# A graph layer kernel: tiles of 125 edges on 125 partitions in place of 128

## The chip, the cores and the metric

The kernel runs on one core of a Trainium2 chip. The metric is the device time of one execution in microseconds. The kernel before takes 1641.72 us, the median of two runs (1639.5 and 1643.93).

## The reference

A graph of 100,000 nodes with 48 features and 25,000 edges goes through two layers. The edges are sorted by destination.

```python
edge_index = jnp.stack([src, dst])
h = jnp.maximum(_layernorm(x, axis=-1), 0.0)
x = x + _L0_gnn_ref(h, L0_gnn_w, L0_gnn_b, src, dst, edge_weight)
    # relu(segment_sum(adj_vals[:, None] * (h @ w)[edge_src], edge_dst) + b)
h = jnp.maximum(_layernorm(x, axis=-1), 0.0)
x = x + _L1_gnn_ref(h, edge_index, edge_attr_32, L1_gnn_W1, L1_gnn_b1, L1_gnn_W2, L1_gnn_b2)
    # tmp = concat([h[dst], h[src], edge_attr]); msg = relu(tmp @ W1 + b1) @ W2 + b2
    # segment_sum(msg, dst)
return x
```

## The kernel before

The 25,000 edges are cut into tiles of P = 128, one edge on a partition, and four tiles (GT) form a group of GE = 512 edges. That makes NG = 49 groups, 196 tiles and 25,088 edges, of which 88 are padding that points to a spare row. The nodes are laid out over the 128 partitions apart from this, in ROWS = 784 rows each; a table in HBM holds for each node its x and the sum of layer 1, 96 numbers.

**Layer 1.** For each group SP loads the edge's indices (`idx`), the destinations of all its edges on every partition (`dst_row`, or in the first 20 groups one line `dst_line` that Pool spreads with a partition broadcast, L293) and the weights. Pool then issues one indirect DMA a tile that gathers 128 rows of x (`gather1`, L284). VectorE and ScalarE normalise them, VectorE compares destinations (L376), TensorE sums the edges of a group that share a destination (`node_sums`, L615) and multiplies by the weights (`product`, L623). ScalarE stages the totals and their row numbers (`stage`, L517 and L518), and Pool adds them to the table with one indirect DMA a tile that accumulates (`add`, L307). ScalarE's queue meanwhile fills the table: it begins the sums with the bias and copies x in pieces of 14 rows.

**Layer 2.** Each tile needs two gathers, from the table, for source and destination. SP loads `idx`, `dst_row` and the edge attributes (`cat`) and, in the first 28 groups, chunks of the table's rows, which VectorE turns into the begun output and ScalarE's queue stores. After that Pool adds the group totals to the output, again four indirect DMAs a group.

**Order on Pool.** `run_layer` writes it out. In layer 1 Pool issues the gathers of 24 groups, then for each further group two halves of the gathers (2 DMAs) with a group of adds (4 DMAs) behind each, and near the end one group of adds per group of gathers; four groups of adds remain for the end. In layer 2 the gathers of 32 groups (8 DMAs each) come first, then three groups of adds per group of gathers (2, 2 and 4 gathers between them), then one for one, then four groups of adds. Two waits matter: `add` waits until every add before has landed, because two adds may touch one row,

```python
pool.wait_ge(layer.staged, g + 1)
wait(pool, layer.added, g * (16 * GT))
```

and a gather waits for the loads of its slot (four slots of buffers, so that SP's loads run four groups ahead).

The change touches the constants, the shapes of buffers, and with them every instruction of an edge tile.

Of the kernel before, what the change touches and what calls it, by code (L numbers as in the profile page):

```python
# [22 lines left out]

N, D, E = 100000, 48, 25000
DE, HID = 32, 128
P = 128
GT = 4
GE = GT * P
NG = -(-E // GE)
# [4 lines left out]

ONE1, ONE2 = ((ahead * beside - LAG) // (beside - 1) for ahead, beside in ((AHEAD1, BESIDE1), (AHEAD2, BESIDE2)))
CHUNK = 28
ROWS = -(-N // (P * CHUNK)) * CHUNK
NPAD = ROWS * P
SPARE = GE
TABLE = NPAD + SPARE  # L40
NC = ROWS // CHUNK
# [7 lines left out]
def gnn_kernel(nc, x, ids, dst_rows, ew, ea, w, b, w1, b1, w2, b2, out):  # L49
# [8 lines left out]
    table = nc.dram_tensor("table", (TABLE, 2 * D), f32, kind="Internal").ap()  # L58
    table_parts = table.rearrange("n (k d) -> (n k) d", k=2)

    x_v = x.rearrange("(p r) d -> p r d", p=P)
    table_halves = table[0:NPAD, :].rearrange("(p r) (k d) -> p r k d", p=P, k=2)
    table_v = table[0:NPAD, :].rearrange("(p r) d -> p (r d)", p=P)
    table_spare = table[NPAD:TABLE, :].rearrange("(p r) d -> p (r d)", p=P)
    out_v = out[0:NPAD, :].rearrange("(p r) d -> p (r d)", p=P)
    out_spare = out[NPAD:TABLE, :].rearrange("(p r) d -> p (r d)", p=P)

    with ExitStack() as ctx:  # L68
# [12 lines left out]
        spare_i = sb("spare_i", [P, GT], i32)  # L81
        spare = sb("spare", [P, GT])
        w_sb = sb("w_sb", [D + 1, D + 1])
        w1_sb = sb("w1_sb", [P, HID])
        w2_sb = sb("w2_sb", [HID, D])
        b1_sb = sb("b1_sb", [1, HID])
        ones = sb("ones", [1, P])
        b_sb = sb("b_sb", [P, D])
        b2_sb = sb("b2_sb", [P, D])
        eps = sb("eps", [P, 1])  # L90

# [17 lines left out]
        sq = sb("sq", [P, SLOTS, 2 * GT, D])  # L109
        var = sb("var", [P, SLOTS, 2 * GT])  # L110
        std = sb("std", [P, SLOTS, 2 * GT])
        sumT = sb("sumT", [P, 2, GE])

        row = sb("row", [P, SLOTS * max(BESIDE1, BESIDE2), GT], i32)
        tot = sb("tot", [P, SLOTS * max(BESIDE1, BESIDE2), GT * D])
# [11 lines left out]
        rstd = sb("rstd", [P, 2 * GT])  # L127
        scale = sb("scale", [P, GT])
        bias2 = sb("bias2", [P, SLOTS, GT, D])
        catT = sb("catT", [P, GE])  # L130
        hid = sb("hid", [P, GT, HID])

        node_rows = sb("node_rows", [P, SLOTS, CHUNK, 2, D])
        x_rows = sb("x_rows", [P, SLOTS, CHUNK, D])

        bias_rows = node_rows[:, 0, :, :, :].rearrange("p r k d -> p (r k) d")[:, 0:PART, :]
        zero = node_rows[:, 1, :, :, :].rearrange("p r k d -> p (r k d)")[:, 0:SPARE // P * 2 * D]

        def bank(name):
            return ctx.enter_context(nc.psum_tensor(name, [P, GE], f32))  # L140

        ps_sum = [bank(f"ps_sum{s}") for s in range(2)]
        ps_out = [bank(f"ps_out{s}") for s in range(2)]
# [71 lines left out]

        @block.sync
        def _(sp):
            sp.dma_start(b_sb[:, :], b.partition_broadcast(P)).then_inc(bias_loaded, 16)

            def load1(g, s, n, for_spread=True):  # L220
                wait(sp, one.h_ready, g - SLOTS + 1)
                sp.dma_start(idx[:, s, :], ids[:, bass.ts(g, 2 * GT)]).then_inc(one.loaded[s], 16)
                if for_spread:
                    sp.dma_start(dst_line[:, s, :], dst_rows[bass.ts(g, GE)].rearrange("(a n) -> a n", a=1)).then_inc(one.loaded[s], 16)
                else:
                    sp.dma_start(dst_row[:, s, :], dst_rows[bass.ts(g, GE)].partition_broadcast(P)).then_inc(one.loaded[s], 16)
                sp.dma_start(weight[:, s, :], ew[:, bass.ts(g, GT)]).then_inc(one.loaded[s], 16)

            for g in range(SLOTS):
                load1(g, g, 0)  # L230
            sp.dma_start(b2_sb[:, :], b2.partition_broadcast(P)).then_inc(consts_loaded, 16)
            sp.dma_start(w1_sb[:, :], w1).then_inc(consts_loaded, 16)
            sp.dma_start(w2_sb[:, :], w2).then_inc(consts_loaded, 16)
            sp.dma_start(b1_sb[:, :], b1.rearrange("(a n) -> a n", a=1)).then_inc(consts_loaded, 16)
            sp.wait_ge(masks_ready, 1)
            sp.dma_start(w_sb[0:D, 0:D], w).then_inc(w_loaded, 16)
            steps(sp, SLOTS, FILLS, load1)
            steps(sp, FILLS, NG, lambda g, s, n: load1(g, s, n, False))

            def load2(g, s, n):  # L240
                wait(sp, two.h_ready, g - SLOTS + 1)
                wait(sp, transposed, g - SLOTS + 1)
                sp.dma_start(idx[:, s, :], ids[:, bass.ts(g, 2 * GT)]).then_inc(two.loaded[s], 16)
                sp.dma_start(dst_row[:, s, :], dst_rows[bass.ts(g, GE)].partition_broadcast(P)).then_inc(two.loaded[s], 16)
                sp.dma_start(cat[:, s, :, 2 * D:], ea[:, bass.ts(g, GT), :]).then_inc(two.loaded[s], 16)

            def load_rows(c, s, n):
                wait(sp, out_ready, c - SLOTS + 1)
                sp.dma_start(node_rows[:, s, :, :, :].rearrange("p r k d -> p (r k d)"),
                             table_v[:, bass.ts(c, CHUNK * 2 * D)]).then_inc(rows_loaded[s], 16)  # L250

            def load2_rows(g, s, n):
                load2(g, s, n)
                load_rows(g, s, n)

            sp.wait_ge(one.h_ready, NG)
            for g in range(SLOTS):
                load2(g, g, 0)
            sp.wait_ge(x_copied, 16 * PARTS)
            sp.wait_ge(one.added, 16 * GT * NG)  # L260
            for g in range(SLOTS):
                load_rows(g, g, 0)
            steps(sp, SLOTS, NC, load2_rows)
            steps(sp, NC, NG, load2)
            sp.wait_ge(two.added, 16 * GT * NG)
            for s in range(SLOTS):
                sp.wait_ge(out_stored[s], 16 * len(range(s, NC, SLOTS)))
            sp.wait_ge(spare_stored, 32)
# [76 lines left out]
        def _(dve):  # L345
# [4 lines left out]
            nc.vector.memset(zero, 0.0).then_inc(zero_ready, 1)  # L350
            dve.wait_ge(bias_loaded, 16)

            nc.vector.tensor_copy(bias_rows, b_sb[:, :].unsqueeze(1).broadcast_to([P, PART, D])).then_inc(bias_filled, 1)
            dve.wait_ge(spare_ready, 1)
            nc.vector.tensor_copy(spare[:, :], spare_i[:, :]).then_inc(consts_set, 1)
            dve.wait_ge(consts_set, 5)
# [72 lines left out]
            def total2(g, s, passed):  # L429

                passed(nc.vector.tensor_tensor(bias2[:, s, :, :], b2_sb[:, :].unsqueeze(1).broadcast_to([P, GT, D]),
                                             over_features(count_all[:, bass.ts(g, GT)]), ALU.mult))
                dve.wait_ge(two.product, g + 1)
                nc.vector.tensor_tensor(tot_all[:, bass.ts(g, GT * D)], ps_out[s % 2][:, 0:GT * D],
                                        bias2[:, s, :, :].rearrange("p t d -> p (t d)"), ALU.add).then_inc(two.tot_ready, 1)

            STEPS2 = 5
# [47 lines left out]
        def _(act):  # L485
# [14 lines left out]
            def sums(layer, g, s, height):  # L500
                act.wait_ge(layer.summed, g + 1)
                wait(act, layer.product, g - 1)
                nc.scalar.activation(sumT[0:height, s % 2, :], ps_sum[s % 2][0:height, :], ACT.Copy).then_inc(layer.sumT_ready, 1)  # L503

            def total1(g, s):
                act.wait_ge(one.product, g + 1)
                product = ps_out[s % 2][:, 0:GT * (D + 1)].rearrange("p (t d) -> p t d", t=GT)
                nc.scalar.activation(count_all[:, bass.ts(g, GT)], product[:, :, D], ACT.Copy)
                nc.scalar.activation(tot_all[:, bass.ts(g, GT * D)].rearrange("p (t d) -> p t d", t=GT), product[:, :, 0:D],
                                     ACT.Copy).then_inc(one.tot_ready, 1)  # L510
# [63 lines left out]
            def group2(g, s, n, with_rows, with_first, with_more, with_one):  # L574
                square(two, g, s, 2 * GT)
                root(two, g, s, 2 * GT)
                act.wait_ge(transposed, g + 1)
                nc.scalar.activation(catT[:, :], ps_catT[:, :], ACT.Copy).then_inc(catT_ready, 1)  # L578
                if begun(g):
                    sums(two, g - 1, (s - 1) % SLOTS, P)  # L580
                act.wait_ge(hidden, g + 1)
                nc.scalar.activation(hid[:, :, :].rearrange("p t d -> p (t d)"), ps_hid[:, :], ACT.Relu).then_inc(hid_ready, 1)  # L582
                if with_rows:
                    store_out(g, s, n)
                if with_first:
# [9 lines left out]
                    .then_inc(out_stored[s], 16)  # L595

            phases(act, group2, (0, NC), (AHEAD2 - 4, AHEAD2 - 2), (AHEAD2, ONE2 - 2), (ONE2 - 2, NG))
            sums(two, NG - 1, (NG - 1) % SLOTS, P)
            for k in (NG + 2, NG + 3):
                stage_one(two, row_all, k, k, AHEAD2, BESIDE2)  # L600

# [1 line left out]
        def _(pe):  # L603
# [8 lines left out]
            def node_sums(layer, g, s, left, height):  # L612

                for t in range(GT):
                    last = nc.tensor.matmul(ps_sum[s % 2][0:height, :], left[:, t, :], same[:, s % 2, t, :],  # L615
                                            start=t == 0, stop=t == GT - 1)
                last.then_inc(layer.summed, 1)

            def product(layer, g, s, right, height, width):
                pe.wait_ge(layer.sumT_ready, g + 1)  # L620
                wait(pe, layer.tot_ready, g - 1)
                for t in range(GT):
                    last = nc.tensor.matmul(ps_out[s % 2][:, tile(t, width)], sumT[0:height, s % 2, tile(t)], right,  # L623
                                            start=True, stop=True)
                last.then_inc(layer.product, 1)

# [9 lines left out]
            def group2(g, s, n):  # L636
# [3 lines left out]
                last.then_inc(transposed, 1)  # L640
                pe.wait_ge(catT_ready, g + 1)
                for t in range(GT):
                    nc.tensor.matmul(ps_hid[:, tile(t)], catT[:, tile(t)], w1_sb[:, :], start=True, stop=False)  # L643
                    last = nc.tensor.matmul(ps_hid[:, tile(t)], ones[:, :], b1_sb[:, :], start=False, stop=True)  # L644
                last.then_inc(hidden, 1)
                if begun(g):
                    product(two, g - 1, (s - 1) % SLOTS, w2_sb[:, :], HID, D)
                pe.wait_ge(hid_ready, g + 1)
                node_sums(two, g, s, hid, P)

            steps(pe, 0, NG, group2)
            product(two, NG - 1, (NG - 1) % SLOTS, w2_sb[:, :], HID, D)
# [35 lines left out]
```

## Time and profile before

| | |
|---|---|
| median of 2 runs | 1641.72 us (1639.5 to 1643.93) |
| span of the profiled execution | 1638.2 us |
| PE busy | 880.6 us (54%) |
| VectorE busy | 558.0 us (34%) |
| ScalarE busy | 299.1 us (18%) |
| Pool busy | 1278.9 us (78%), 1010 instructions |

Busy time counts what an engine executes. Pool's indirect DMA instructions count as busy while Pool prepares the transfer; the transfer itself then runs on the 16 DMA engines. The idle time ahead of an instruction is shown with what ended it, "issue" where the profile shows no wait.

### The profile page before, as it was taken

The page shows a single profiled execution, that of the slowest core. Times are in us where ns is not written, and L with a number is a line of the kernel's source. Part 1 is how long each engine was busy: PE and PEld are TensorE (multiplying, and loading weights), DVE is VectorE, ACT ScalarE, POOL GpSimd, SP SyncE. Part 2 cuts the span into 40 slices and gives each one's busy share as a digit, 9 for nine tenths or more (in the row PEclk, how much of TensorE's full clock was granted, in tenths as well). Part 3 has the DMA queues.
Part 4 walks back from the last instruction along what each step waited for, and adds up shares of the span by engine and source line. Part 5 has one row for each costly group of instructions (what it writes and reads, how often), then busy time and mean ns, then how long its engine had stood idle before and what let it go on. Part 6 is the DMA issues. An engine that isn't in the chain of part 4 may idle for free. (4 is left out here: it accounts for less than half of the span.)

```text
span 1638.2 us, 12913 instructions
## 1 busy us (share of the span) xinstructions
PE 880.6 (54%) x2548; PEld 453.1 (28%) x2548; DVE 558.0 (34%) x1948; ACT 299.1 (18%) x982; POOL 1278.9 (78%) x1010
## 2 busy tenths in 40 slices
PE   2888433333333244229999999965333543345472
PEld 0333111111111011115555555533222322223241
DVE  3788312222222223135565655521112111121220
ACT  1445211111111112102222222211001110011010
POOL 5887777888887778677777777788888888888875
PEclk9989766666566567558778777775655566555565
DMA  3999644444444355467777775332222322232222
GB/s 65 188 178 168 85 61 61 61 61 61 61 61 61 43 78 65 59 223 230 250 253 238 256 243 170 100 47 28 29 31 27 37 29 27 30 32 32 24 25 10
DMA packets 345094, 155.05 MB, mean 95 GB/s; under 512 B 318101, under 2 KB 321622, under 8 KB 341482
## 3 DMA queue, kind: packets, MB, share of 16 engines
q0 software_dynamic: 75264, 33.78, 19.7%
q10 hardware_dynamic: 206816, 58.11, 16.5%
q1 hardware_dynamic: 62986, 62.91, 13.5%
q14 instruction: 25, 0.20, 0.0%
q8 instruction: 3, 0.05, 0.0%
HBM read 106.24 MB, written 67.73 MB: 106 GB/s over the span
## 5 line engine op out<-in xcount | busy, mean ns | idle before, releaser
L284 POOL DMA_INDIRECT raw<-table,idx x392 | 428.2, 1092 | 121.8 <-issue 111.3
L615 PE MATMUL ps_sum<-same,wh 128*49 128x512 f32 x392 | 245.8, 785 | 373.2 <-DVE wh L418 373.2
L307 POOL DMA_INDIRECT table<-tot,row x196 | 311.7, 1590 | 90.8 <-issue 74.1
L307 POOL DMA_INDIRECT out_rows<-tot,row x196 | 314.0, 1602 | 68.0 <-issue 67.4
L615 PE MATMUL ps_sum<-same,hid 128*128 128x512 f32 x392 | 271.5, 856 | 0.7 <-ACT hid L582 0.7
L284 POOL DMA_INDIRECT raw<-in_x,idx x196 | 207.1, 1057 | 57.4 <-issue 50.3
L445 DVE SCALAR_TENSOR_TENSOR x<-raw 128x384 f32<-128x384 f32 x49 | 27.4, 560 | 605.9 <-DMA raw<-table,idx 605.9
L639 PE MATMUL ps_catT<-ident,cat 128*128 128x128 f32 x196 | 38.2, 328 | 319.9 <-DVE cat L461 319.5
L615 PEld LDWEIGHTS ps_sum<-same,wh 128*49 128x49 f32 x392 | 58.3, 161 | 521.3 <-DVE wh L418 350.6
L493 ACT ACTIVATE sq<-xc 128x192 f32<-128x192 f32 (+1 forms) x98 | 43.3, 441 | 729.5 <-DVE xc L384 729.2
L376 DVE TENSOR_SCALAR same<-dst_row,dst_col 128x512 f32<-128x512 int32 x392 | 170.8, 496 | 4.9 <-POOL dst_row L293 4.9
L615 PEld LDWEIGHTS ps_sum<-same,hid 128*128 128x128 f32 x392 | 107.2, 288 | 128.1 <-issue 127.1
L380 DVE TENSOR_REDUCE total<-raw 128x4 f32<-128x192 f32 x49 | 17.2, 352 | 359.5 <-DMA raw<-in_x,idx 359.5
L643 PE MATMUL ps_hid<-w_sb,catT 128*128 128x128 f32 x392 | 117.4, 389 | 33.6 <-ACT catT L578 33.6
L623 PE MATMUL ps_out<-w_sb,sumT 49*128 49x49 f32 (+1 forms) x784 | 134.0, 323 | 2.1 <-ACT sumT L503 2.1
L623 PEld LDWEIGHTS ps_out<-w_sb,sumT 49*128 49x128 f32 (+1 forms) x784 | 120.2, 233 | 52.8 <-issue 41.8
L639 PEld LDWEIGHTS ps_catT<-ident,cat 128*128 128x128 f32 x196 | 27.2, 165 | 352.4 <-DVE cat L461 340.5
L644 PE MATMUL ps_hid<-b_sb,ones 1*128 1x128 f32 x392 | 118.4, 390 | 0.0
L643 PEld LDWEIGHTS ps_hid<-w_sb,catT 128*128 128x128 f32 x392 | 72.6, 232 | 71.2 <-ACT catT L578 48.0
L644 PEld LDWEIGHTS ps_hid<-b_sb,ones 1*128 1x128 f32 x392 | 72.9, 231 | 31.1 <-issue 15.9
L503 ACT ACTIVATE sumT<-ps_sum 49x512 f32<-49x512 f32 (+1 forms) x98 | 57.9, 591 | 77.8 <-issue 67.7
L541 ACT ACTIVATE scalar_scratch<-same 128x128 bf16<-128x128 f32 x147 | 59.4, 406 | 53.2 <-DVE same L376 53.1
(53 smaller groups left out, 632.6 us busy)
## 6 DMA issues: line engine op xcount, KB each, us to landing
node_rows<-table SPq DMA_DIRECT2D x28, 1344.0 KB, 7.9
dst_row<-in_dst_rows SPq DMA_DIRECT2D x78, 256.0 KB
table<-node_rows ACTq DMA_DIRECT2D x56, 336.0 KB
table<-in_x ACTq DMA_DIRECT2D x56, 336.0 KB
out_rows<-x_rows ACTq DMA_DIRECT2D x28, 672.0 KB, 7.0
raw<-table,idx POOLq DMA_INDIRECT x392, 3.4
raw<-in_x,idx POOLq DMA_INDIRECT x196
table<-tot,row POOLq DMA_INDIRECT x196, 3.2
```

Source lines behind the costliest of these rows:

```text
L284: pool.indirect_dma_start(to, None, source, bass.IndirectOffsetOnAxis(ap=idx[:, s, column:column + 1], axis=0), bounds_check=NPAD - 1, oob ...
L307: pool.indirect_dma_start(to, bass.IndirectOffsetOnAxis(ap=row[:, o, t:t + 1], axis=0), tot[:, o, t * D:(t + 1) * D], None, compute_op=ALU ...
L376: last = nc.vector.tensor_scalar(same[:, s % 2, t, :], dst_row[:, s, :], dst_col[:, s, t:t + 1], None, ALU.is_equal)
L445: passed(own, nc.vector.scalar_tensor_tensor(out=x1[:, s, :, :], in0=parts[:, :, D:2 * D], scalar=0.0, in1=parts[:, :, 0:D], op0=ALU.max, ...
L493: nc.scalar.activation(sq[:, s, 0:count, :], xc[:, s, 0:count, :], ACT.Square).then_inc(layer.squared, 1)
L503: nc.scalar.activation(sumT[0:height, s % 2, :], ps_sum[s % 2][0:height, :], ACT.Copy).then_inc(layer.sumT_ready, 1)
L541: nc.scalar.activation(scalar_scratch[:, t * (t - 1) // 2 * P:t * (t + 1) // 2 * P], same[:, s % 2, t, 0:t * P], ACT.Copy, accum_out=n_til ...
L615: last = nc.tensor.matmul(ps_sum[s % 2][0:height, :], left[:, t, :], same[:, s % 2, t, :], start=t == 0, stop=t == GT - 1)
L623: last = nc.tensor.matmul(ps_out[s % 2][:, tile(t, width)], sumT[0:height, s % 2, tile(t)], right, start=True, stop=True)
L639: last = nc.tensor.transpose(ps_catT[:, tile(t)], cat[:, s, t, :], ident[:, :])
L643: nc.tensor.matmul(ps_hid[:, tile(t)], catT[:, tile(t)], w1_sb[:, :], start=True, stop=False)
L644: last = nc.tensor.matmul(ps_hid[:, tile(t)], ones[:, :], b1_sb[:, :], start=False, stop=True)
```

## The change

P becomes 125, so that a group has 500 edges, NG becomes 50 and there are 200 tiles and no padded edge. A new constant PN = 128 keeps the node layout (table, output, node chunks, bias rows) on 128 partitions. Buffers whose partitions are features keep their height (HID = 128, or 2·D + DE = 128), and PSUM banks keep 512 columns, of which the group uses 500.

```diff
-P = 128
+P = 125
+PN = 128
 GT = 4
 GE = GT * P
 NG = -(-E // GE)
@@
-ROWS = -(-N // (P * CHUNK)) * CHUNK
-NPAD = ROWS * P
+ROWS = -(-N // (PN * CHUNK)) * CHUNK
+NPAD = ROWS * PN
@@
-        sumT = sb("sumT", [P, 2, GE])
+        sumT = sb("sumT", [HID, 2, GE])
@@
-            return ctx.enter_context(nc.psum_tensor(name, [P, GE], f32))
+            return ctx.enter_context(nc.psum_tensor(name, [PN, GT * HID], f32))
@@
-                nc.scalar.activation(sumT[0:height, s % 2, :], ps_sum[s % 2][0:height, :], ACT.Copy).then_inc(layer.sumT_ready, 1)
+                nc.scalar.activation(sumT[0:height, s % 2, :], ps_sum[s % 2][0:height, 0:GE], ACT.Copy).then_inc(layer.sumT_ready, 1)
@@
-                    last = nc.tensor.matmul(ps_out[s % 2][:, tile(t, width)], sumT[0:height, s % 2, tile(t)], right,
+                    last = nc.tensor.matmul(ps_out[s % 2][0:P, tile(t, width)], sumT[0:height, s % 2, tile(t)], right,
@@
-                node_sums(two, g, s, hid, P)
+                node_sums(two, g, s, hid, HID)
```

The waits stay as they are; the loops run to 50. On Pool, the end of layer 1 stood so before: behind the loop, four gathers (L284) and four adds (L307) for each of the last groups, and then the adds that remain, 4 + 16 in one row.

```order
L196 COMPARE_AND_BRANCH
L284 DMA raw<-in_x,idx 128x48 x4
L307 DMA table<-tot,row 201728x48 x4
L284 DMA raw<-in_x,idx 128x48 x4
L307 DMA table<-tot,row 201728x48 x4
L284 DMA raw<-in_x,idx 128x48 x4
L307 DMA table<-tot,row 201728x48 x4
L284 DMA raw<-in_x,idx 128x48 x4
L307 DMA table<-tot,row 201728x48 x4
L284 DMA raw<-in_x,idx 128x48 x4
L307 DMA table<-tot,row 201728x48 x20
```

The same place of Pool in the changed kernel (its lines are one higher there):

```order
L197 COMPARE_AND_BRANCH
L285 DMA raw<-in_x,idx 125x48 x4
L308 DMA table<-tot,row 201704x48 x4
L285 DMA raw<-in_x,idx 125x48 x4
L308 DMA table<-tot,row 201704x48 x4
L285 DMA raw<-in_x,idx 125x48 x4
L308 DMA table<-tot,row 201704x48 x4
L285 DMA raw<-in_x,idx 125x48 x4
L308 DMA table<-tot,row 201704x48 x4
L285 DMA raw<-in_x,idx 125x48 x4
L308 DMA table<-tot,row 201704x48 x4
L285 DMA raw<-in_x,idx 125x48 x4
L308 DMA table<-tot,row 201704x48 x20
```

One more pair of four gathers and four adds stands there, and each gather has 125 rows; nothing changes its place. The end of layer 2 on Pool stood so before, behind the last three-adds turn:

```order
L284 DMA raw<-table,idx 128x96 x8
L307 DMA out_rows<-tot,row 100864x48 x4
L284 DMA raw<-table,idx 128x96 x8
L307 DMA out_rows<-tot,row 100864x48 x4
L284 DMA raw<-table,idx 128x96 x8
L307 DMA out_rows<-tot,row 100864x48 x20
```

and in the changed kernel it reads:

```order
L285 DMA raw<-table,idx 125x96 x8
L308 DMA out_rows<-tot,row 100852x48 x4
L285 DMA raw<-table,idx 125x96 x8
L308 DMA out_rows<-tot,row 100852x48 x4
L285 DMA raw<-table,idx 125x96 x8
L308 DMA out_rows<-tot,row 100852x48 x4
L285 DMA raw<-table,idx 125x96 x8
L308 DMA out_rows<-tot,row 100852x48 x20
```

Here a group of eight gathers and four adds has been added in the same way.

## Rows read from the trace of the kernel before

**Rows 1.** The page's head and part 2: busy tenths in 40 slices of the span.

```profile
span 1638.2 us, 12913 instructions
POOL 5887777888887778677777777788888888888875
DMA  3999644444444355467777775332222322232222
```

**Rows 2.** Groups by line on POOL: count | busy us, mean ns | idle before, releasers.

```profile
L284 POOL DMA_INDIRECT raw<-table,idx x392 | 428.2, 1092 | 121.8 <-issue 111.3 <-DMA out_rows<-tot,row 6.7 <-DMA table<-tot,row 2.5
L307 POOL DMA_INDIRECT out_rows<-tot,row x196 | 314.0, 1602 | 68.0 <-issue 67.4 <-ACT tot L518 0.6
L307 POOL DMA_INDIRECT table<-tot,row x196 | 311.7, 1590 | 90.8 <-issue 74.1 <-DMA table<-tot,row 16.7
L284 POOL DMA_INDIRECT raw<-in_x,idx x196 | 207.1, 1057 | 57.4 <-issue 50.3 <-DMA table<-tot,row 4.9 <-DMA weight<-in_ew 1.9
```

**Rows 3.** Timeline of POOL, layer 2: last adds of a group, gathers, next adds.

```profile
1176.94 1.55 POOL L307 DMA_INDIRECT out_rows<-tot,row  x1 [0.30 <-issue]
1178.80 1.07 POOL L284 DMA_INDIRECT raw<-table,idx  x1 [0.30 <-issue]
1180.17 1.04 POOL L284 DMA_INDIRECT raw<-table,idx  x1 [0.31 <-issue]
1181.52 1.63 POOL L307 DMA_INDIRECT out_rows<-tot,row  x1 [0.30 <-issue]
```

**Rows 4.** Timeline of POOL, end of layer 2: nothing between two groups of adds.

```profile
1592.19 1.55 POOL L307 DMA_INDIRECT out_rows<-tot,row  x1 [0.30 <-issue]
1596.01 1.55 POOL L307 DMA_INDIRECT out_rows<-tot,row  x1 [2.27 <-issue]
```

**Rows 5.** Timeline of layer 1: loads and copies issued where an add waits.

```profile
314.75 0.60 ACTq L533 DMA_DIRECT2D table<-in_x  x1
...
315.52 0.33 SPq L226 DMA_DIRECT2D dst_row<-in_dst_rows  x1
...
317.19 1.04 POOL L284 DMA_INDIRECT raw<-in_x,idx  x1 [0.31 <-issue]
...
319.14 1.62 POOL L307 DMA_INDIRECT table<-tot,row  x1 [0.91 <-DMA table<-tot,row]
```

**Rows 6.** DMA queues in 164:660 (layer 1 with adds): packets, MB, share of 16 engines.

```profile
q10 hardware_dynamic: 94190, 17.93, 20.9%
q1 hardware_dynamic: 10012, 6.19, 6.3%
```

**Rows 7.** DMA queues in 702:1069 (layer 2, gathers alone), and a load's count.

```profile
q1 hardware_dynamic: 28722, 48.64, 41.6%
q0 software_dynamic: 8192, 12.60, 13.9%
q10 hardware_dynamic: 4032, 19.27, 12.9%
dst_row<-in_dst_rows SPq DMA_DIRECT2D x31, 256.0 KB
```

**Rows 8.** DMA queue in 1202.9:1208: one dst_row load and one cat load.

```profile
q1 hardware_dynamic: 816, 0.33, 25.6%
```

**Rows 9.** DMA queue and its issues in 1593:1640: adds alone.

```profile
q0 software_dynamic: 2472, 0.42, 19.9%
out_rows<-tot,row POOLq DMA_INDIRECT x17, 3.1
```

**Rows 10.** The page's part 3: the indirect DMAs' queue over the whole span.

```profile
q0 software_dynamic: 75264, 33.78, 19.7%
```

**Rows 11.** The gathers of layer 2 by tile, in 702:1069 and then in 1070:1592.

```profile
L284 POOL DMA_INDIRECT raw<-table,idx x258: 992/997/2377, 702.3 to 1068.8; - x129
...
L284 POOL DMA_INDIRECT raw<-table,idx x134: 992/1042/1080, 1077.9 to 1584.7; - x134
```

**Rows 12.** TensorE and VectorE against Pool: all engines in 702:1069.

```profile
702.00:1069.00 367.00, 322.71 (x1085) 189.85 (x1086) 202.69 (x460) 78.19 (x165) 288.32 (x258) 0.78 0.68 220
```

More of the change, by code:

```diff
@@ L59, in gnn_kernel @@
     table_parts = table.rearrange("n (k d) -> (n k) d", k=2)
-    x_v = x.rearrange("(p r) d -> p r d", p=P)
-    table_halves = table[0:NPAD, :].rearrange("(p r) (k d) -> p r k d", p=P, k=2)
-    table_v = table[0:NPAD, :].rearrange("(p r) d -> p (r d)", p=P)
+    x_v = x.rearrange("(p r) d -> p r d", p=PN)
+    table_halves = table[0:NPAD, :].rearrange("(p r) (k d) -> p r k d", p=PN, k=2)
+    table_v = table[0:NPAD, :].rearrange("(p r) d -> p (r d)", p=PN)
     table_spare = table[NPAD:TABLE, :].rearrange("(p r) d -> p (r d)", p=P)
-    out_v = out[0:NPAD, :].rearrange("(p r) d -> p (r d)", p=P)
+    out_v = out[0:NPAD, :].rearrange("(p r) d -> p (r d)", p=PN)
     out_spare = out[NPAD:TABLE, :].rearrange("(p r) d -> p (r d)", p=P)
@@ L83, in gnn_kernel @@
         w_sb = sb("w_sb", [D + 1, D + 1])
-        w1_sb = sb("w1_sb", [P, HID])
+        w1_sb = sb("w1_sb", [2 * D + DE, HID])
         w2_sb = sb("w2_sb", [HID, D])
@@ L87, in gnn_kernel @@
         ones = sb("ones", [1, P])
-        b_sb = sb("b_sb", [P, D])
+        b_sb = sb("b_sb", [PN, D])
         b2_sb = sb("b2_sb", [P, D])
@@ L129, in gnn_kernel @@
         bias2 = sb("bias2", [P, SLOTS, GT, D])
-        catT = sb("catT", [P, GE])
+        catT = sb("catT", [2 * D + DE, GE])
         hid = sb("hid", [P, GT, HID])
-        node_rows = sb("node_rows", [P, SLOTS, CHUNK, 2, D])
-        x_rows = sb("x_rows", [P, SLOTS, CHUNK, D])
+        node_rows = sb("node_rows", [PN, SLOTS, CHUNK, 2, D])
+        x_rows = sb("x_rows", [PN, SLOTS, CHUNK, D])
         bias_rows = node_rows[:, 0, :, :, :].rearrange("p r k d -> p (r k) d")[:, 0:PART, :]
-        zero = node_rows[:, 1, :, :, :].rearrange("p r k d -> p (r k d)")[:, 0:SPARE // P * 2 * D]
+        zero = node_rows[0:P, 1, :, :, :].rearrange("p r k d -> p (r k d)")[:, 0:SPARE // P * 2 * D]
         def bank(name):
-            return ctx.enter_context(nc.psum_tensor(name, [P, GE], f32))
+            return ctx.enter_context(nc.psum_tensor(name, [PN, GT * HID], f32))
         ps_sum = [bank(f"ps_sum{s}") for s in range(2)]
@@ L217, in _ @@
         def _(sp):
-            sp.dma_start(b_sb[:, :], b.partition_broadcast(P)).then_inc(bias_loaded, 16)
+            sp.dma_start(b_sb[:, :], b.partition_broadcast(PN)).then_inc(bias_loaded, 16)
             def load1(g, s, n, for_spread=True):
@@ L351, in _ @@
             dve.wait_ge(bias_loaded, 16)
-            nc.vector.tensor_copy(bias_rows, b_sb[:, :].unsqueeze(1).broadcast_to([P, PART, D])).then_inc(bias_filled, 1)
+            nc.vector.tensor_copy(bias_rows, b_sb[:, :].unsqueeze(1).broadcast_to([PN, PART, D])).then_inc(bias_filled, 1)
             dve.wait_ge(spare_ready, 1)
@@ L433, in total2 @@
                 dve.wait_ge(two.product, g + 1)
-                nc.vector.tensor_tensor(tot_all[:, bass.ts(g, GT * D)], ps_out[s % 2][:, 0:GT * D],
+                nc.vector.tensor_tensor(tot_all[:, bass.ts(g, GT * D)], ps_out[s % 2][0:P, 0:GT * D],
                                         bias2[:, s, :, :].rearrange("p t d -> p (t d)"), ALU.add).then_inc(two.tot_ready, 1)
@@ L502, in sums @@
                 wait(act, layer.product, g - 1)
-                nc.scalar.activation(sumT[0:height, s % 2, :], ps_sum[s % 2][0:height, :], ACT.Copy).then_inc(layer.sumT_ready, 1)
+                nc.scalar.activation(sumT[0:height, s % 2, :], ps_sum[s % 2][0:height, 0:GE], ACT.Copy).then_inc(layer.sumT_ready, 1)
             def total1(g, s):
                 act.wait_ge(one.product, g + 1)
-                product = ps_out[s % 2][:, 0:GT * (D + 1)].rearrange("p (t d) -> p t d", t=GT)
+                product = ps_out[s % 2][0:P, 0:GT * (D + 1)].rearrange("p (t d) -> p t d", t=GT)
                 nc.scalar.activation(count_all[:, bass.ts(g, GT)], product[:, :, D], ACT.Copy)
@@ L577, in group2 @@
                 act.wait_ge(transposed, g + 1)
-                nc.scalar.activation(catT[:, :], ps_catT[:, :], ACT.Copy).then_inc(catT_ready, 1)
+                nc.scalar.activation(catT[:, :], ps_catT[:, 0:GE], ACT.Copy).then_inc(catT_ready, 1)
                 if begun(g):
-                    sums(two, g - 1, (s - 1) % SLOTS, P)
+                    sums(two, g - 1, (s - 1) % SLOTS, HID)
                 act.wait_ge(hidden, g + 1)
-                nc.scalar.activation(hid[:, :, :].rearrange("p t d -> p (t d)"), ps_hid[:, :], ACT.Relu).then_inc(hid_ready, 1)
+                nc.scalar.activation(hid[:, :, :].rearrange("p t d -> p (t d)"), ps_hid[0:P, 0:GT * HID], ACT.Relu).then_inc(hid_ready, 1)
                 if with_rows:
@@ L597, in _ @@
             phases(act, group2, (0, NC), (AHEAD2 - 4, AHEAD2 - 2), (AHEAD2, ONE2 - 2), (ONE2 - 2, NG))
-            sums(two, NG - 1, (NG - 1) % SLOTS, P)
+            sums(two, NG - 1, (NG - 1) % SLOTS, HID)
             for k in (NG + 2, NG + 3):
@@ L614, in node_sums @@
                 for t in range(GT):
-                    last = nc.tensor.matmul(ps_sum[s % 2][0:height, :], left[:, t, :], same[:, s % 2, t, :],
+                    last = nc.tensor.matmul(ps_sum[s % 2][0:height, 0:GE], left[:, t, :], same[:, s % 2, t, :],
                                             start=t == 0, stop=t == GT - 1)
@@ L642, in group2 @@
                 for t in range(GT):
-                    nc.tensor.matmul(ps_hid[:, tile(t)], catT[:, tile(t)], w1_sb[:, :], start=True, stop=False)
-                    last = nc.tensor.matmul(ps_hid[:, tile(t)], ones[:, :], b1_sb[:, :], start=False, stop=True)
+                    nc.tensor.matmul(ps_hid[0:P, tile(t, HID)], catT[:, tile(t)], w1_sb[:, :], start=True, stop=False)
+                    last = nc.tensor.matmul(ps_hid[0:P, tile(t, HID)], ones[:, :], b1_sb[:, :], start=False, stop=True)
                 last.then_inc(hidden, 1)
```

## The prediction

> **What bounds the kernel now.** I read the page's slices first. Pool is the only engine that is busy at 70% or more from end to end, while the DMA engines are full only early and in the middle [rows 1]. The groups by line then say why 70 to 80% is in fact all of Pool's time: its 980 indirect DMAs take 1261 us busy (428.2 + 314.0 + 311.7 + 207.1) and nearly all the idle time ahead of them is "issue" [rows 2]. In the timeline that idle time is a constant 0.30 us ahead of each instruction [rows 3], so it is part of the price of an instruction and no wait: 980 × 0.30 = 294 us. Together 1555 of the span's 1638.2 us. The rest is the start (some 22 us), and real waits on Pool. Those I find by taking 196 × 0.30 = 58.8 from the idle time of the adds of layer 1, 90.8: 32 us [rows 2]. Some 10 us of it are the four pauses of the closing adds, of the kind that layer 2 shows too, 2.27 us where nothing stands between two groups of adds [rows 4]. The other 22 us stand where an add waits for the adds before it while a dst_row load and a copy of x run [rows 5]. TensorE comes nearest otherwise, 322.7 of 367 us where layer 2 only gathers, against Pool's 288.3 plus 258 × 0.30 = 77, which is 366 [rows 12]: Pool is still full there and TensorE 12% below. So a change is worth what it does to the number and the price of Pool's DMAs, and to the landing of the adds.
>
> **What the change does, part by part.**
>
> *Four more tiles.* Each layer has a group more. Layer 1 gets 4 gathers at 1.057 + 0.30 = 1.36 us, 5.4 us, and 4 adds at 1.590 + 0.30 = 1.89 us, 7.6 us. Layer 2 gets 8 gathers at 1.092 + 0.30 = 1.39 us, 11.1 us, and 4 adds at 1.602 + 0.30 = 1.90 us, 7.6 us [rows 2]. Sum 31.7 us, all of it on the path. The order of instructions does not change, so no wait is added by it; the group comes in the one-for-one part, where four or eight gathers cover the landing of the adds.
>
> *Three rows fewer per DMA.* The trace has only DMAs of 128 rows, so what a row costs Pool is bounded from both sides. Lower end: all of the busy time goes with the rows. Then 1261 us fall by 88/25,088 = 0.35%, 4.4 us, only the 20 extra issue times remain, 6.0 us, and the sum is +1.6 in place of +31.7. Upper end of what is plain: a DMA costs what it costs whatever its rows, +31.7. Rows that speak: a gather of table rows (384 bytes) and one of x rows (192 bytes) both go down to 1.0 us, so bytes cost nothing; an add costs 0.5 us more than a gather. The adds issue 144 packets each, since 17 adds show 2472 packets less a few at the window's edge [rows 9]; the whole queue's 75,264 packets [rows 10] are 392 adds × 144 = 56,448 and then 18,816 / 588 = 32 for a gather. So 16 data packets of 8 rows, one for each DMA engine, and 16 that signal. 125 rows over 16 engines still need 8 rows on most of them. I take the upper end, the price fixed: the last row of eight is missing on three engines only.
>
> *The shorter operations.* 500 columns in place of 512 take 2.3% from the matmuls, compares and copies of a group. None of it is on the path; TensorE's margin in layer 2 grows slightly.
>
> *The loads of SP.* 128 rows go evenly on 16 engines, 125 only on five, 25 each; if a load is cut evenly, fewer engines carry more. One dst_row and one cat load take 25.6% of 16 engines for 5.1 us, 20.9 engine-us [rows 8], 1.3 us on each of 16. In layer 1 the 22 us of waits lie where such loads and copies of x collide with the landing adds [rows 5]; SP's queue has 6.3 of the 27.2% that the two queues take there [rows 6], so 5.2 us of the waits are its. I let this part double, +5 us; the ends are 0 (loads spread as today) and +11 (25 rows in place of 8 on an engine, three times the part). In layer 2 the loads of 31 groups are 31 × 20.9 = 648 engine-us, 11% of 16 engines over 367 us. Shares there sum to 41.6 + 13.9 + 12.9 = 68.4% [rows 7]. If five engines had to carry the 11% alone, they would stand at 68.4 − 11 + 35 = 93%, under full, with buffers for four groups ahead: I cost this at nothing. If that cover fails, the gathers there, whose longest take 2.4 us against 1.0 at the median while later ones stay below 1.1 [rows 11], stretch further: their excess today is 288.3 − 258 × 1.04 = 20 us [rows 11, 12], and doubled it would be +20.
>
> The Trainium skill speaks against this change. Its page "Trainium Kernel Development and Optimization" (Best Practices) says to tile always to 128 partitions. Its page "DMA: Bandwidth & Descriptors" (Why a DMA increments its semaphore by 16 and not by 1) says that a DMA runs on the largest number of engines up to 16 that divides its slowest dimension, with exceptions for some direct copies from Pool: 125 rows would go on 5 engines, and the trace has no such row count to agree or disagree. By that rule for SP's loads only, the sum is the one I take; by it for the indirect DMAs too, the landing rival below.
>
> *Sum.* 1638.2 + 31.7 + 5 = 1674.9 us of span. The median of the runs lies 3.5 us above the profiled span, so 1678 us, 2.2% slower.
>
> **The rivals.**
>
> *Rows have a price (not slower).* Mechanism: Pool writes a descriptor per row, and its price is in the rows. Then +1.6 + 5 gives 1638.2 + 6.6 + 3.5 = 1648 us; half of the price in rows gives 1663. It decides against slower when more than about an eighth of the busy price is in the rows, with the 5 us of loads (the limit is 1674.6, 4 us below my sum, and the rows could save 30). For it: an add with 112 packets more costs 0.5 us more. Against it: packets are not rows, and eight rows per engine remain.
>
> *The adds land later.* Mechanism: an add's 144 packets take 19.9% of 16 engines over 47 us for 17 adds, 8.8 engine-us each [rows 9]: 0.55 us on 16 engines, 1.76 us on five, +1.2 us. After a group's last add the next group starts 2.27 us later where nothing covers it [rows 4], and 3.03 us later behind two gathers (1178.49 to 1181.52) [rows 3]: 0.75 us of slack at best, about 0.65 as the closing pauses go up to 2.4. Of the 1.2 us, 0.55 would show at 68 places with two gathers between adds (40 groups of adds in layer 1, 28 in layer 2), 37 us; in the 20 turns of layer 1 one of the two waits already and takes the full 1.2, 13 us more; and 1.2 at each of nine closing pauses, 11 us. That is +61: 1739 us. For it: the shape of the rows. Against it: nothing in these rows shows fewer than 16 engines for an indirect DMA.
>
> *Pool's preparation gets dearer.* Mechanism: if descriptors are written 16 at a time, one per engine, and the split becomes uneven, there are more turns. From rows: +0.1 us on each of 1000 DMAs is +100, and at the price of the add's extra 0.5 us for every DMA it is +500. It shows from about 0.1 us: 1780 to 2180 us. No row speaks for it beyond the difference between gather and add.
>
> *Fewer packets, cheaper DMAs (faster).* If Pool's price goes with packets, 0.5 us for 112 of them or 4.5 ns each, and a gather on five engines writes 5 + 5 in place of 32, that is −0.1 us on 600 gathers: −60 us, 1618. To be faster by 2% it would have to be more than that, with no later landing.
>
> **How the numbers follow.** About 2% is what can be told from no change here: 1609 and 1674.6 us are the limits. Chances: my forecast (1665 to 1700) 0.45; rows have a price (1640 to 1665) 0.17; later landing (1700 to 1790) 0.20; dearer preparation (above 1790) 0.12; cheaper DMAs (below 1640) 0.06. The range 1640 to 1790 leaves 0.18 out. Faster 0.05; same 0.17 + 0.01 + a third of my own case, 0.15, together 0.33; slower the rest, 0.62. The forecast's own range is 1665 to 1700.
>
> **What would show it.** In the changed profile: 400 gathers of the table and 200 of the other three kinds, with means 1.09, 1.06, 1.59 and 1.60 us. Means lower by 2% would show the first rival; a packet count of the indirect queue that is not about 144 per add and 32 per gather, with closing pauses of 3.5 us in place of 2.3, the second; gathers well above 1.1 us or adds well above 1.6 the third, well below 1.0 the fourth. The waits of layer 1's adds beyond 0.30 us each should stay near 32 us plus 5, and the slices of layer 2's gather stage should not lengthen beyond one part in fifty. The prediction is wrong above all if the DMA engines that carry an indirect DMA change in number, since then both its landing and its preparation have prices that no row of this trace has.

## The result and the profile after

| | before | after |
|---|---|---|
| median | 1641.72 us (1639.5 to 1643.93, 2 runs) | 2020.48 us (2016.09 to 2024.87, 2 runs) |
| span of the profiled execution | 1638.2 us | 2023.1 us |
| Pool busy | 1278.9 us | 1618.3 us |

The change makes the kernel 1.230 times as slow (95% interval 1.222 to 1.238). The prediction was 1678 us with a range of 1640 to 1790, and the time lies far above the range.

The page of the changed kernel: head, slices of Pool and DMA, and the queue of the indirect DMAs (packets, MB, share of 16 engines). A packet is one piece that a DMA engine moves.

```profile
span 2023.1 us, 13127 instructions
...
POOL 6888777877777888678888888888888888888886
...
DMA  4886333323333334447766674222222222222211
...
q0 software_dynamic: 201600, 35.20, 17.3%
```

Against [rows 1] Pool bounds the kernel as before. The queue moves 35.20 MB, hardly more than the 33.78 of [rows 10], but in 201,600 packets in place of 75,264. The groups by line on Pool, where they answer to [rows 2]:

```profile
L285 POOL DMA_INDIRECT raw<-table,idx x400 | 538.2, 1345 | 124.9 <-issue 122.7 <-DMA out_rows<-tot,row 1.8 <-DMA cat<-in_ea 0.3
L308 POOL DMA_INDIRECT out_rows<-tot,row x200 | 401.6, 2008 | 78.2 <-issue 76.1 <-DMA out_rows<-tot,row 2.0
L308 POOL DMA_INDIRECT table<-tot,row x200 | 398.6, 1993 | 124.7 <-issue 77.0 <-DMA table<-tot,row 47.8
L285 POOL DMA_INDIRECT raw<-in_x,idx x200 | 262.5, 1312 | 59.1 <-issue 55.9 <-DMA table<-tot,row 2.1 <-DMA weight<-in_ew 0.8
```

There are the 20 more DMAs, but each of the 1000 has also become dearer: gathers from 1057 to 1312 and from 1092 to 1345 ns, adds from 1590 to 1993 and from 1602 to 2008 ns. Busy time of these groups rises from 1261.0 to 1600.9 us, 340 us; idle time ahead of them from 338.0 to 386.9, 49 us. Together 389 us, where the span grows by 385; of the 340 us 26 are the 20 more DMAs at the old prices. In the idle time of layer 1's adds the share put down to their own landing rises from 16.7 to 47.8 us. Seven eighths of the 389 us are time in which Pool prepares DMAs.

The end of layer 2 in the timeline (Pool), which answers to [rows 4], and the queue over that stretch, 1976:2022, which answers to [rows 9]:

```profile
1971.18 1.96 POOL L308 DMA_INDIRECT out_rows<-tot,row  x1 [0.30 <-issue]
1976.01 1.98 POOL L308 DMA_INDIRECT out_rows<-tot,row  x1 [2.87 <-issue]
```

```profile
q0 software_dynamic: 6656, 0.42, 18.6%
...
out_rows<-tot,row POOLq DMA_INDIRECT x16, 3.9
```

16 adds make 6656 packets, 416 each. An add of 128 rows makes 144 = 16 × 8 + 16 (8 rows and one signal on each engine). 416 is 16 × 25 + 16: all 16 engines now get 25 packets and a signal, although 125 rows fill only five of them with 25. The sizes in the trace say the same: of the 416 packets 125 have 192 bytes, one row each, 275 have 8 bytes and 16 have 4. In [rows 9]'s stretch of adds alone the trace before has up to 30 packets of 192 bytes under way at once, and in this one there are up to 10: near two for each of 16 engines, and two for each of five. The closing pauses grow from 2.3 or 2.4 to 2.8 or 2.9 us, and the time to landing from 3.1 to 3.9.

The dearer add is Pool's own work and no wait for a full queue: the add at 1976.01 starts when all adds before it have landed, and takes 1.98 us where the one ahead of it took 1.96.

### The profile page after: what moved, and what is told of

It is laid out like the page before. It is cut to its first block and busy times, and to the rows that moved or that the text cites. A ratio compares the mean times of both kernels' runs of the same rounds, so it can differ in the third digit from the quotient of the medians.

```text
span 2023.1 us, 13127 instructions
## 1 busy us (share of the span) xinstructions
PE 928.7 (46%) x2600; PEld 481.8 (24%) x2600; DVE 581.4 (29%) x1987; ACT 303.2 (15%) x1002; POOL 1618.3 (80%) x1030
## 3 DMA queue, kind: packets, MB, share of 16 engines
q0 software_dynamic: 201600, 35.20, 17.3%
## 5 line engine op out<-in xcount | busy, mean ns | idle before, releaser
L285 POOL DMA_INDIRECT raw<-table,idx x400 | 538.2, 1345 | 124.9 <-issue 122.7
L308 POOL DMA_INDIRECT table<-tot,row x200 | 398.6, 1993 | 124.7 <-issue 77.0
L616 PE MATMUL ps_sum<-same,wh 125*49 125x500 f32 x400 | 254.2, 796 | 527.0 <-DVE wh L419 527.0
L308 POOL DMA_INDIRECT out_rows<-tot,row x200 | 401.6, 2008 | 78.2 <-issue 76.1
L285 POOL DMA_INDIRECT raw<-in_x,idx x200 | 262.5, 1312 | 59.1 <-issue 55.9
L616 PE MATMUL ps_sum<-same,hid 125*128 125x500 f32 x400 | 278.3, 863 | 0.7 <-ACT hid L583 0.7
L377 DVE TENSOR_SCALAR same<-dst_row,dst_col 125x500 f32<-125x500 int32 x400 | 190.3, 537 | 4.3 <-POOL dst_row L294 4.3
L644 PE MATMUL ps_hid<-w_sb,catT 128*125 128x128 f32 x400 | 130.3, 419 | 33.8 <-ACT catT L579 33.8
L616 PEld LDWEIGHTS ps_sum<-same,hid 125*128 125x128 f32 x400 | 112.6, 296 | 129.5 <-issue 128.5
L624 PE MATMUL ps_out<-w_sb,sumT 49*125 49x49 f32 (+1 forms) x800 | 137.2, 324 | 2.6 <-ACT sumT L504 2.6
L624 PEld LDWEIGHTS ps_out<-w_sb,sumT 49*125 49x125 f32 (+1 forms) x800 | 123.4, 236 | 54.1 <-issue 44.6
L645 PE MATMUL ps_hid<-b_sb,ones 1*125 1x128 f32 x400 | 130.4, 417 | 0.0
```

The costliest lines, as they stand in the source:

```text
L285: pool.indirect_dma_start(to, None, source, bass.IndirectOffsetOnAxis(ap=idx[:, s, column:column + 1], axis=0), bounds_check=NPAD - 1, oob ...
L308: pool.indirect_dma_start(to, bass.IndirectOffsetOnAxis(ap=row[:, o, t:t + 1], axis=0), tot[:, o, t * D:(t + 1) * D], None, compute_op=ALU ...
L377: last = nc.vector.tensor_scalar(same[:, s % 2, t, :], dst_row[:, s, :], dst_col[:, s, t:t + 1], None, ALU.is_equal)
L616: last = nc.tensor.matmul(ps_sum[s % 2][0:height, 0:GE], left[:, t, :], same[:, s % 2, t, :], start=t == 0, stop=t == GT - 1)
L624: last = nc.tensor.matmul(ps_out[s % 2][0:P, tile(t, width)], sumT[0:height, s % 2, tile(t)], right, start=True, stop=True)
L644: nc.tensor.matmul(ps_hid[0:P, tile(t, HID)], catT[:, tile(t)], w1_sb[:, :], start=True, stop=False)
```

## The experiments

My theory after this: an indirect DMA runs its rows on the largest number of engines up to 16 that divides the row count, all 16 get as many packets as the fullest one, and Pool pays for each such turn (a turn is one row of the fullest engine, with what the others get beside it). Rivals: a fixed surcharge for any count that is no multiple of 16; or SP's loads, now also on fewer engines, slow everything by contention.

### One more group, nothing else: groups50

```diff
-NG = -(-E // GE)
+NG = 50
```

> 128 rows as before, but 50 groups of 512 edges, the last one all padding. Both theories: only the 12 gathers and 8 adds more, at 1.36 and 1.39, 1.89 and 1.90 us, 31.7 us, so 1673 us. If the number of groups carries more than that (a wait of the one-for-one part), it is above 1685.

Measured 1677.59 us (4 runs), with 1644.13 for the kernel before on that chip: ratio 1.020 (1.016 to 1.025), +33 us (26 to 41 by that interval). The term for the four more tiles, 31.7, fits. Its gathers are the measure for p126 below:

```profile
L284 POOL DMA_INDIRECT raw<-table,idx x400 | 435.6, 1089 | 124.2 <-issue 113.1 <-DMA out_rows<-tot,row 7.3 <-DMA table<-tot,row 2.6
...
L284 POOL DMA_INDIRECT raw<-in_x,idx x200 | 209.7, 1048 | 58.6 <-issue 52.1 <-DMA table<-tot,row 4.6 <-DMA weight<-in_ew 1.5
```

### Three rows back into each indirect DMA: dma128

The tiles keep 125 edges, and everything else of the change stays. The staging buffers `row` and `tot` get 128 partitions like the buffers in the diff; their partitions 125 to 127 are set once, to rows of the spare part and to zeros. `idx` is loaded on 128 partitions for it, with zeros in the last three, so these gather row 0.

```diff
-        idx = sb("idx", [P, SLOTS, 2 * GT], i32)
-        raw1 = sb("raw1", [P, SLOTS, GT, D])
-        raw2 = sb("raw2", [P, SLOTS, GT, 2, 2 * D])
+        idx = sb("idx", [PN, SLOTS, 2 * GT], i32)
+        raw1 = sb("raw1", [PN, SLOTS, GT, D])
+        raw2 = sb("raw2", [PN, SLOTS, GT, 2, 2 * D])
...
-            nc.gpsimd.iota(spare_i[:, :], pattern=[[P, GT]], base=NPAD, channel_multiplier=1).then_inc(spare_ready, 1)
+            nc.gpsimd.iota(spare_i[:, :], pattern=[[PN, GT]], base=NPAD, channel_multiplier=1).then_inc(spare_ready, 1)
```

> The changed kernel with its tiles of 125 edges, but each indirect DMA carries 128 rows (three rows more that gather row 0 and add zeros to spare rows); idx is loaded on 128 partitions for it. Theory of turns: all of Pool's price and the adds' landing come back, gathers 1.06 to 1.09 and adds 1.59 to 1.60 us, 1673 us plus what the narrower loads of dst_row, weight and cat cost, 0 to 11. Rival, the loads on fewer engines slow Pool's preparation through contention: it stays well above 1800 us.

Measured 1679.51 us (4 runs), ratio 1.023 (1.018 to 1.027). Pool's groups by line:

```profile
L289 POOL DMA_INDIRECT raw<-table,idx x400 | 437.1, 1093 | 124.2 <-issue 112.8 <-DMA out_rows<-tot,row 7.0 <-DMA table<-tot,row 2.6
L312 POOL DMA_INDIRECT out_rows<-tot,row x200 | 320.5, 1602 | 69.0 <-issue 69.0
L312 POOL DMA_INDIRECT table<-tot,row x200 | 317.6, 1588 | 95.6 <-issue 75.3 <-DMA table<-tot,row 20.3
L289 POOL DMA_INDIRECT raw<-in_x,idx x200 | 212.1, 1060 | 58.9 <-issue 53.2 <-DMA table<-tot,row 4.3 <-DMA weight<-in_ew 1.4
```

All four prices are back at those of [rows 2], and the waits for landing nearly so (20.3 us against 16.7). So 341 of the 379 us go away with the row count of the indirect DMAs. The load of `idx` is wider here as well; that it has no part in this follows from gather125 and add125 below, where all loads stay as before. Carrying three useless rows is far cheaper than leaving them out.

### The loads on 128 partitions as well: dma128_loads128

`weight` and `cat` are changed in the same way.

```diff
-        dst_row = sb("dst_row", [P, SLOTS, GE], i32)
+        dst_row = sb("dst_row", [PN, SLOTS, GE], i32)
...
-                sp.dma_start(dst_row[:, s, :], dst_rows[bass.ts(g, GE)].partition_broadcast(P)).then_inc(two.loaded[s], 16)
+                sp.dma_start(dst_row[:, s, :], dst_rows[bass.ts(g, GE)].partition_broadcast(PN)).then_inc(two.loaded[s], 16)
```

> As dma128, and the loads of dst_row, weight and cat go to 128 partitions too. Against dma128 it shows the loads' part alone: my prediction said 5 us (0 to 11), so 1668 to 1678 us here; the rival that contention of the loads matters says a gain of far more.

Measured 1679.66 us (4 runs) beside 1679.51: no difference, where 1668 to 1678 was expected, and the waits of layer 1's adds do not fall (22.9 us put down to landing, 20.3 in dma128). The contention rival falls. My 5 us for the loads do not show; as the four runs of each kernel spread over 6 to 7 us, a term of that size is not excluded either.

### 126 rows in place of 125: p126

```diff
-P = 125
+P = 126
```

> The changed kernel with 126 rows in place of 125, again 50 groups. Theory of turns: an indirect DMA runs on the largest number of engines up to 16 that divides its rows (126: 14 engines, 9 rows each; 125: 5 engines, 25 each), and Pool pays per row of one engine, 0.015 us for a gather and 0.024 us for an add by before and after (0.255/17 and 0.403/17). Then gathers cost 0.015 and adds 0.024 more than before: +19, with the 32 of the group 1692 us. Rival, a surcharge for every count that is not a multiple of 16: gathers 1.31, adds 1.99 as at 125, some 2020 us.

Measured 1723.38 us (4 runs), ratio 1.048 (1.044 to 1.052). Page and groups of p126:

```profile
q0 software_dynamic: 83200, 34.03, 18.4%
```

```profile
L285 POOL DMA_INDIRECT raw<-table,idx x400 | 469.1, 1173 | 124.2 <-issue 113.7 <-DMA out_rows<-tot,row 7.3 <-DMA table<-tot,row 2.6
L308 POOL DMA_INDIRECT out_rows<-tot,row x200 | 321.0, 1605 | 69.4 <-issue 67.0 <-DMA out_rows<-tot,row 2.4
...
L308 POOL DMA_INDIRECT table<-tot,row x200 | 318.1, 1591 | 100.2 <-issue 79.7 <-DMA table<-tot,row 20.5
L285 POOL DMA_INDIRECT raw<-in_x,idx x200 | 223.5, 1118 | 59.1 <-issue 53.1 <-DMA table<-tot,row 4.9 <-DMA weight<-in_ew 1.1
```

One row more than 125 takes 297 us off, so a fixed surcharge for odd counts is out. Taking 32 packets for each of the 600 gathers leaves 64,000 for 400 adds, 160 each: 16 × 9 + 16, that is nine turns, as 126 rows on 14 engines give. The theory stands, its price list does not, and the time is 31 us above the 1692 expected: adds cost no more than at 128 rows, and gathers 0.07 and 0.08 us more against groups50 (1048 and 1089 ns) where I expected 0.015. That is the 46 us between the two kernels (692.6 − 645.3 = 47 us of gathers).

### Gathers alone and adds alone: gather125, add125

The kernel before with 49 groups and all its loads; in one the gathers, in the other the adds take 125 of the 128 rows (R = 125), so that each leaves out three edges of every tile. The gather kernels also clear `raw1` and `raw2` once at the start.

```diff
-                pool.indirect_dma_start(to, None, source, bass.IndirectOffsetOnAxis(ap=idx[:, s, column:column + 1], axis=0),
+                pool.indirect_dma_start(to[0:R], None, source, bass.IndirectOffsetOnAxis(ap=idx[0:R, s, column:column + 1], axis=0),
```

```diff
-                    pool.indirect_dma_start(to, bass.IndirectOffsetOnAxis(ap=row[:, o, t:t + 1], axis=0),
-                                            tot[:, o, t * D:(t + 1) * D], None, compute_op=ALU.add).then_inc(layer.added, 16)
+                    pool.indirect_dma_start(to, bass.IndirectOffsetOnAxis(ap=row[0:R, o, t:t + 1], axis=0),
+                                            tot[0:R, o, t * D:(t + 1) * D], None, compute_op=ALU.add).then_inc(layer.added, 16)
```

> The kernel before, 49 groups, with every gather cut to 125 rows (the last three edges of each tile are left out of the gathers, so the output is not the reference's). Theory of turns: 588 gathers at +0.25 us, +149, so 1791 us; adds unchanged at 1.59 to 1.60. Rival, contention of the loads: 1642 us, no change.

> The kernel before, 49 groups, with every add cut to 125 rows (three edges of each tile are left out of the sums). Theory of turns: 392 adds at +0.40 us, +158, plus the waits for their landing, which the changed kernel shows at up to 43 us: 1800 to 1843 us; gathers unchanged. Rival, contention: no change.

Measured 1782.75 and 1842.43 us (2 runs each), the kernel before at 1645.95 on that chip: +137 (ratio 1.084, 1.076 to 1.092) and +196 us (1.120, 1.111 to 1.129). Layer 1's adds in gather125, and then the adds of add125 with that kernel's queue from its page:

```profile
L311 POOL DMA_INDIRECT table<-tot,row x196 | 311.8, 1591 | 82.1 <-issue 76.8 <-DMA table<-tot,row 5.4
```

```profile
L309 POOL DMA_INDIRECT out_rows<-tot,row x196 | 397.2, 2027 | 80.5 <-issue 74.8 <-DMA out_rows<-tot,row 3.2 <-ACT tot L520 2.4
L309 POOL DMA_INDIRECT table<-tot,row x196 | 395.3, 2017 | 119.9 <-issue 75.1 <-DMA table<-tot,row 44.3 <-ACT tot L520 0.6
```

```profile
q0 software_dynamic: 181888, 34.42, 17.6%
```

The packets again are 588 × 32 + 392 × 416. The two effects add up: 137 × 600/588 + 196 × 400/392 = 340 us, and with the 33 of the group 373, against 379 measured. For the gathers 149 were expected; the interval of the ratio, 124 to 152 us, holds that. Longer gathers give the adds more time to land, and the idle time ahead of layer 1's adds falls (82.1 us against 90.8). For the adds, preparation takes 167 us more (792.5 busy against 625.7) and the idle time ahead of them 42 us more (200.4 against 158.8), together 208, where the profiled span grows by 203 (1841.1 against 1638.2). The 42 us are the later landing, in size as in the changed kernel.

### The price of a row count: gathersweep, addsweep

Both are the kernel before with a row count that changes from one buffer slot to the next.

```diff
+ROWS_X, ROWS_T = (128, 127, 100, 96), (126, 124, 120, 112)
@@
+                R = (ROWS_X if source is x else ROWS_T)[s % 4]
```

(in addsweep `ADD_1, ADD_2`, the same numbers, taken by the adds' staging slot). The rows above each count are left out.

> The kernel before with a row count of the gathers that goes by buffer slot: 128, 127, 100, 96 in layer 1 and 126, 124, 120, 112 in layer 2 (the rows above are left out). Theory of turns, 0.94 us + 0.015 us per row of one engine: 128 (16 engines, 8 rows) 1.00 at the median, 127 (1, 127) 2.8, 100 (10, 10) 1.03, 96 (16, 6) 0.97; 126 (14, 9) 1.01, 124 (4, 31) 1.34, 120 (15, 8) 1.00, 112 (16, 7) 0.98. Rival, a surcharge for counts that are no multiple of 16: 127, 100, 126, 124 and 120 all at 1.25, the others at 1.0.

> The kernel before with a row count of the adds that goes by staging slot: 128, 127, 100, 96 in layer 1 and 126, 124, 120, 112 in layer 2 (the rows above are left out). Theory of turns, 0.024 us per row of one engine from 1.55 at the shortest with 8: 127 (1, 127) 4.4, 100 (10, 10) 1.60, 96 (16, 6) 1.50; 126 (14, 9) 1.57, 124 (4, 31) 2.1, 120 (15, 8) 1.55, 112 (16, 7) 1.53. Rival, a fixed surcharge: 127, 100, 126, 124 and 120 all at 1.95.

Timeline of gathersweep, Pool: one gather each of groups of 128, 127 and 100 rows in layer 1, then of 126 and 124 in layer 2.

```profile
80.40 1.00 POOL L288 DMA_INDIRECT raw<-in_x,idx  x1 [0.30 <-issue]
...
87.99 2.61 POOL L288 DMA_INDIRECT raw<-in_x,idx  x1 [0.31 <-issue]
...
100.48 1.06 POOL L288 DMA_INDIRECT raw<-in_x,idx  x1 [0.31 <-issue]
...
775.71 1.05 POOL L288 DMA_INDIRECT raw<-table,idx  x1 [0.30 <-issue]
...
784.16 1.37 POOL L288 DMA_INDIRECT raw<-table,idx  x1 [0.30 <-issue]
```

Timeline of addsweep, Pool: adds of 128, 127, 100 and 96 rows in layer 1, of 126 and 124 in layer 2.

```profile
178.23 1.57 POOL L309 DMA_INDIRECT table<-tot,row  x1 [0.30 <-issue]
...
190.47 4.71 POOL L309 DMA_INDIRECT table<-tot,row  x1 [0.30 <-issue]
...
246.10 1.59 POOL L309 DMA_INDIRECT table<-tot,row  x1 [0.30 <-issue]
...
267.59 1.43 POOL L309 DMA_INDIRECT table<-tot,row  x1 [0.30 <-issue]
...
1284.97 1.59 POOL L309 DMA_INDIRECT out_rows<-tot,row  x1 [0.30 <-DMA out_rows<-tot,row]
...
1312.27 2.19 POOL L309 DMA_INDIRECT out_rows<-tot,row  x1 [0.30 <-issue]
```

The shortest instruction of each count in the two timelines (125: gather125 and add125), with the engines and rows each that the theory gives:

| rows | engines × rows | gather us | add us |
|---|---|---|---|
| 96 | 16 × 6 | 0.95 | 1.42 |
| 112 | 16 × 7 | 0.97 | 1.46 |
| 128 | 16 × 8 | 0.99 | 1.55 |
| 120 | 15 × 8 | 1.05 | 1.60 |
| 126 | 14 × 9 | 1.04 | 1.58 |
| 100 | 10 × 10 | 1.04 | 1.59 |
| 125 | 5 × 25 | 1.27 | 1.98 |
| 124 | 4 × 31 | 1.35 | 2.19 |
| 127 | 1 × 127 | 2.59 | 4.69 |

The split itself can be checked by the packets of addsweep. By the theory, 16 for each turn and 16 signals, its 392 adds of eight counts make 167,168, and with 32 for each of the 588 gathers 185,984. The page counts just that:

```profile
q0 software_dynamic: 185984, 33.87, 18.4%
```

The price follows the rows on one engine, not the rows of the DMA: 100 rows cost what 126 do, and 127 rows cost a gather 2.6 times and an add three times what 128 cost. From 31 to 127 rows per engine a gather rises by 1.24/96 = 0.013 us per row and an add by 2.50/96 = 0.026, near the 0.015 and 0.024 of the theory. Two things it lacked. With 16 engines an add rises faster, by 0.13 us from 6 to 8 rows on each. And there is a step of about 0.05 us below 16 engines: 120 rows have eight per engine as 128 do, and cost 0.06 and 0.05 more. The size of this step is not sure, since one count differs by some 0.03 us from kernel to kernel: the shortest gather and add of 126 rows took 1.07 and 1.55 us in p126, against 1.04 and 1.58 here, so adds show no step there. The fixed surcharge of the rival is out but for this step.

As whole kernels, with one execution each, gathersweep and addsweep took 1753.31 and 1876.52 us; these mix eight counts each and say no more than the rows above.

## Why the prediction was wrong

**What bounds the kernel** was read rightly: the loss came on Pool's indirect DMAs and on the adds' landing (340 and 49 us of busy and idle time, span +385).

**Four more tiles**, 31.7 us: right within the noise, 33 measured (26 to 41).

**Three rows fewer per DMA**: this step failed. I argued that 125 rows over 16 engines still leave eight on most, kept the price fixed at 31.7 as the upper end, and took that end. The rows do not go over 16 engines. They are cut evenly, five engines take 25 each, and for an add the other eleven get 25 packets too that carry none of the rows. Gathers cost 0.25 us and adds 0.40 more, 314 us for the 600 and 400 of them, where the term stood at nothing. I had what it takes to form this case. The packet count of [rows 9, 10] said eight rows on each of 16 engines, and the even cut stood in my own step on SP's loads. What a longer list on one engine costs Pool stood in no row. The Trainium skill had the cut written down: its page "DMA: Bandwidth & Descriptors" (Why a DMA increments its semaphore by 16 and not by 1) gives the rule of the largest divisor up to 16. The runs agree for indirect DMAs, by the adds' packet counts of 16 × 9 at 126 rows and 16 × 25 at 125 beside the signals, and by the 185,984 packets of addsweep. I named the rule and then let it change only the landing.

**The third rival**, dearer preparation, was the case that came, by about the mechanism given (turns of 16, uneven split), and 1780 to 2180 us held the time. I gave it 0.12, on the ground that no row spoke for it. No row spoke against it either: the trace had a single row count, so its price was unbounded there, and the range should have held that case.

**The adds land later** came as well, but smaller: the closing pauses grew by 0.5 us and not by 1.2, and the waits by 42 us in add125 and by 43 here (49 less the 6 for 20 issue times), where I had 61. The work of an add stayed the same (18.6% of 16 engines over 46 us for 16 adds, 8.6 engine-us against 8.8). Dividing that by five engines charged the engines that carry rows with all of it, also with the signals and the small packets of the others.

**The loads of SP**, 5 us: no difference between dma128 and dma128_loads128, within runs that spread over 6 to 7 us. Two slips in their working move nothing: 22 us × 6.3/27.2 is 5.1 us and not 5.2, and 68.4 − 11 + 35 is 92% and not 93%. **The shorter operations** and the cover of TensorE were off the path as said.

**Rows have a price** fell in its sign: from 128 to 125 rows the price rises. Where the count stays on 16 engines its premise holds in part, an add of 96 rows taking 1.42 us against 1.55 at 128. **Cheaper DMAs** fell with it, since the number of packets grows with fewer engines: to 416 from 144 for an add, and to 58.7 from 32 for the mean gather (201,600 less 400 × 416, over 600).

What stays open: whether Pool's cost per turn is that of the data rows, of the packets for the idle engines, or of both, since all runs have them together; and why a whole kernel at 126 rows pays 0.07 to 0.08 us a gather and nothing an add, where the sweeps show 0.05 and 0.03.

## What to carry to other kernels

The row count of an indirect DMA sets on how many engines its rows go, and with it what Pool pays. Here 96, 112 and 128 rows were cheapest, 100, 120 and 126 cost up to 0.08 us more than 128, and 124, 125 and 127 were dear. So keep the count at a multiple of 16, and fill up with harmless rows (here three that gather row 0 and add zeros to spare rows) before trimming. Where a bound engine's instruction is about to get a shape that the trace does not contain, its price is the largest unknown of the sum, and the range has to hold what an uneven split would do to it.

## What the runs showed of the hardware

An add of 125 rows made 416 packets where 128 rows made 144; 126 rows made 160. Leaving out one row can triple the price: an add took Pool 1.55 us at 128 rows and 4.69 at 127, a gather 0.99 and 2.59. SP's loads over 125 partitions in place of 128, by contrast, changed nothing that the runs could tell (1679.5 against 1679.7 us).
